# TensorE reads the second layer's expert weights in place, by a register address

## What was changed

The table `experts` is laid out anew, with the second layer (W2) first, then the first layer (W1), then the bias b1. `down` takes its moving operand from `experts` itself, at an address from a register, in place of `wbuf`. To have the expert numbers TensorE reads those of four chunks (eight values) from `chunk_tab` into registers ahead of every fourth `up`. The copies into `wbuf` leave W2 out: for a wide chunk only the two bias columns are left, for a narrow one W1 and the bias.

```diff
-LEFT_OUT = {CJ: HID, 1: 0}
+PE_BATCH = 4
+LEFT_OUT = {CJ: HT * P + HID, 1: HT * P}
...
             def up(c):
                 t, m = c % 2, c % BUFS
...
+                if c == 0:
+                    pe.wait_ge(s_exp, 16 * EXPERT_LOADS)
+                    pe.wait_ge(s_tbm, 16)
+                if c == EARLY:
+                    pe.wait_ge(s_tbm, 32)
+                if c % PE_BATCH == 0:
+                    n = min(PE_BATCH, CHUNKS - c)
+                    _, v = nc.values_load_multi_w_load_instructions(
+                        chunk_tab[0:1, 4 * c:4 * (c + n)].rearrange("o (c v) -> o c v", v=4)[:, :, 1:3],
+                        [mybir.EngineType.PE])
+                    chosen.extend(nc.s_assert_within(
+                        e, 0, E - 1, skip_runtime_bounds_check_because="the table holds numbers of experts") for e in v)
                 pe.wait_ge(s_w, c + 1)
...
-                            last = pe.matmul(ps_h[t][s][:, h, 0:P], wbuf[:, m, s, h * P:(h + 1) * P],
+                            last = pe.matmul(ps_h[t][s][:, h, 0:P], wbuf[:, m, s, (HT + h) * P:(HT + h + 1) * P],
                                              xsT_narrow[:, t], start=True, stop=True)
...
                             last = pe.matmul(ps_y[t][:, j], gT[:, t, s, h, j * P:(j + 1) * P],
-                                             wbuf[:, m, s, HID + h * P:HID + (h + 1) * P],
+                                             experts[:, bass.ds(chosen[2 * c + s], 1), h * P:(h + 1) * P]
+                                             .rearrange("p o c -> p (o c)"),
                                              start=s + h == 0, stop=s + h == HT)
...
-                if skip:
+                if tiles(c) == CJ:
```

More of the change, by code:

```diff
@@ L381, in _ @@
             sp.dma_start(b2b[:, :, :], b2[None, :, :].to_broadcast([P, E, P])).then_inc(s_exp, 16)
-            sp.dma_start(experts[:, :, 0:HID], W1.rearrange("e d h -> d e h")).then_inc(s_exp, 16)
+            sp.dma_start(experts[:, :, HT * P:HT * P + HID], W1.rearrange("e d h -> d e h")).then_inc(s_exp, 16)
             for k in range(HT):
-                sp.dma_start(experts[:, :, HID + k * P:HID + (k + 1) * P],
+                sp.dma_start(experts[:, :, k * P:(k + 1) * P],
                              W2[:, k * P:(k + 1) * P, :].rearrange("e h d -> h e d")).then_inc(s_exp, 16)
-                sp.dma_start(experts[:, :, HID + HT * P + k], b1[:, k * P:(k + 1) * P].rearrange("e h -> h e"),
+                sp.dma_start(experts[:, :, PACK - HT + k], b1[:, k * P:(k + 1) * P].rearrange("e h -> h e"),
                              allow_slow_non_contiguous=True).then_inc(s_exp, 16)
@@ L447, in _ @@
                 g += n
-            pool.tensor_copy(w1_hl[:, :, 0], experts[:, :, 0:HID]).then_inc(s_b2, 1)
+            pool.tensor_copy(w1_hl[:, :, 0], experts[:, :, HT * P:HT * P + HID]).then_inc(s_b2, 1)
             pool.wait_ge(s_b2, 1)
-            pool.tensor_tensor(w1_hl[:, :, 1], experts[:, :, 0:HID], w1_hl[:, :, 0].bitcast(F32), ALU.subtract)\
+            pool.tensor_tensor(w1_hl[:, :, 1], experts[:, :, HT * P:HT * P + HID], w1_hl[:, :, 0].bitcast(F32), ALU.subtract)\
                 .then_inc(s_b2, 1)
@@ L1198, in chunk_transpose @@
                 last.then_inc(s_psxs, 1)
+            chosen = []
             def up(c):
```

## The computation

```python
B, S, D, E, H, K = (4, 2048, 128, 8, 256, 2)
...
gate_scores = x @ Wg + bg
_, idx = jax.lax.top_k(gate_scores, K)
mask = jax.nn.one_hot(idx, E, dtype=x.dtype).sum(axis=-2)
...
h = jax.nn.gelu(jnp.einsum('td,edh->teh', xf, W1) + b1[None], approximate=False)
y = jnp.einsum('teh,ehd->ted', h, W2) + b2[None]
out = jnp.einsum('ted,te->td', y, mf)
...
x = x + _L0_gnn_ref(_layernorm(x, axis=-1), adj, ...)
x = x + _L0_ffn_ref(_layernorm(x, axis=-1), ...)
```

## Where the time went without the edit

| | before |
|---|---|
| median of 3 runs | 524.09 us (523.4 to 524.36) |
| the profiled execution's own time | 526.07 us |
| its span | 524.0 us |
| TensorE busy (matmul) | 466.9 us, 89% |
| VectorE busy | 394.0 us, 75% |
| ScalarE busy | 351.0 us, 67% |
| GpSimd busy | 297.7 us, 57% |

### Its profile

One profiled execution on the slowest core, in us unless ns is written; L12 is line 12 of the kernel. 1 busy time (PEld: TensorE's weight loads), 2 busy tenths in 40 slices (PEclk: granted clock), 3 DMA queues, 4 the chain that ended last, 5 costly groups with the idle time before them and its releaser, 6 DMA issues.

```text
span 524.0 us, 13703 instructions
## 1 busy us (share of the span) xinstructions
PE 466.9 (89%) x3750; PEld 426.5 (81%) x3750; DVE 394.0 (75%) x1701; ACT 351.0 (67%) x911; POOL 297.7 (57%) x303
## 2 busy tenths in 40 slices
PE   4959999999999966678999989999999999999994
PEld 3747888888888856678999889889989989889884
DVE  3599999999999977677666676766766767666752
ACT  4546777777876735266777767767767767767763
POOL 0282776777776773775556455455555455455553
PEclk9998999999999989899999999999999999999998
DMA  8796454454543321222222212222212122122110
GB/s 223 205 331 210 151 154 153 149 154 145 163 150 110 94 74 37 74 83 67 74 68 73 59 53 72 63 64 68 64 60 77 56 68 68 49 63 68 52 38 5
DMA packets 66748, 52.27 MB, mean 100 GB/s; under 512 B 10521, under 2 KB 62371, under 8 KB 66673
## 3 DMA queue, kind: packets, MB, share of 16 engines
q1 hardware_dynamic: 56576, 34.19, 23.4%
q0 software_dynamic: 9088, 17.07, 9.0%
q10 hardware_dynamic: 1008, 0.14, 0.2%
HBM read 30.53 MB, written 22.66 MB: 101 GB/s over the span
## 4 chain that ended last, share of the span: by engine, by line
PE 51%; DVE 23%; issue 10%; DVEq 7%; SPq 4%; ACT 4%; DMA 1%; POOL 0%; POOLq 0%; ACTq 0%
PE bank L1220 13%; PE bank L1234 12%; DVEq L937 6%; PE bank L1139 5%; PE bank L1154 4%; PE bank L1164 4%; PE bank L1147 4%; DVE xs L954 4%; DVE xb L969 3%; PE bank L1120 2%; PE bank L1128 2%; DVE xsT L989 1%; DVE row L659 1%; PE bank L1215 1%; PE bank L1197 1%
## 5 line engine op out<-in xcount | busy, mean ns | idle before, releaser
L469 POOL DMA_INDIRECT out_rows<-ob,out_ids x156 | 158.5, 1016 | 136.3 <-DVE ob L1000 97.7
L548 ACT ACTIVATE gT<-bank,wbuf 128x256 f32<-128x256 f32 (+1 forms) x368 | 132.5, 443 | 82.3 <-PE bank L1220 44.2
L460 POOL DMA_INDIRECT rows_by_group<-row,pos x128 | 123.8, 967 | 63.4 <-issue 39.1
L1234 PE MATMUL bank<-wbuf,gT 128*128 128x128 f32 x1248 | 154.3, 275 | 0.4 <-ACT gT L548 0.4
L1234 PEld LDWEIGHTS bank<-wbuf,gT 128*128 128x128 f32 x1248 | 146.9, 192 | 0.6 <-ACT gT L548 0.6
L1220 PE MATMUL bank<-xsT,w1buf 128*128 128x256 f32 x768 | 106.5, 288 | 11.2 <-DVE xsT L989 9.2
L1220 PEld LDWEIGHTS bank<-xsT,w1buf 128*128 128x128 f32 x768 | 95.2, 190 | 18.5 <-issue 17.8
L944 DVE CAST w1buf<-w_hl 128x512 fp32r x64 | 28.1, 440 | 60.7 <-issue 60.7
L499 ACT ACTIVATE gz<-xin,bias,rstd 128x128 f32<-128x128 f32 x128 | 52.3, 480 | 1.8 <-DVE bias L649 1.8
L954 DVE TENSOR_SCALAR xs<-rows 128x128 f32<-128x128 f32 x156 | 49.5, 368 | 0.0
L969 DVE SCALAR_TENSOR_TENSOR xb<-rows,b_pair 128x128 f32<-128x128 f32 x156 | 48.3, 342 | 0.0
(11 more groups left out here) (146 smaller groups left out, 676.5 us busy)
## 6 DMA issues: line engine op xcount, KB each, us to landing
rows<-rows_by_group SPq DMA_DIRECT2D x64, 132.0 KB
xin<-in_x SPq DMA_DIRECT2D x32, 256.0 KB
ain<-in_adj SPq DMA_DIRECT2D x32, 256.0 KB, 3.8
rows_by_group<-pad_rows SPq DMA_DIRECT2D x4, 924.0 KB, 7.5
out_rows<-ob,out_ids POOLq DMA_INDIRECT x156, 2.4
rows_by_group<-row,pos POOLq DMA_INDIRECT x128
rows<-rows_by_group SPq DMA_DIRECT2D x28, 66.0 KB
experts<-in_L_ffn_W SPq DMA_DIRECT2D x1, 1024.0 KB, 8.5
```

The costliest lines, as they stand in the source:

```text
L460: pool.indirect_dma_start(rows_dram, bass.IndirectOffsetOnAxis(ap=pos[:, pair % 4, g:g + 1], axis=0), row[:, r, b, E:E + ROW], None).then_ ...
L469: pool.indirect_dma_start(out, bass.IndirectOffsetOnAxis(ap=out_ids[:, m, j:j + 1], axis=0), ob[:, m, j], None, bounds_check=TOKENS - 1, o ...
L548: last = act.activation(gT[:, t, s, h, 0:size], ps_h[t][s][:, h, 0:size], ACT.Gelu, bias=wbuf[:, m, s, PACK - HT + h:PACK - HT + h + 1])
L1234: last = pe.matmul(ps_y[t][:, j], gT[:, t, s, h, j * P:(j + 1) * P], wbuf[:, m, s, HID + h * P:HID + (h + 1) * P], start=s + h == 0, stop= ...
```

## On the chip

Change in run time: +4.9%.

The changed kernel takes 549.62 us as a median of 4 runs (545.51 to 553.46), against 524.11 us before. The ratio is 1.0488 with a 95% interval from 1.0404 to 1.0572, so it is 25.5 us slower. The profiled execution is the slowest of the four: it took 553.46 us, with a span of 551.4 us.

A forecast was written before the change was run, and what follows sets the result against it. The prediction took TensorE as the bound in the expert stage, with VectorE second at nearly its pace. It summed 524 - 10 (shorter copies) + 18 (loads) + 2 (addresses) = 534 us, range 510 to 560.

The forecast's parts named there:

- VectorE's relief: Shorter copies into `wbuf` free 16 us of VectorE; on TensorE's path this was taken to return 10 us.
- the two sides of the sum: Expert stage: 10 us returned by shorter VectorE copies, against 18 us of loads and 2 us of addresses on TensorE's queue.
- Exposure of the loads: TensorE's 23 batches of register loads ahead of `up`: 0.8 us of each not hidden, 18 us in all.
- Addresses: Register addresses for 624 matmuls on TensorE: 0.1 to 0.2 us each, nearly hidden under matmul passes, 2 us in all.
- The strongest way to the other side: TensorE's loads and addresses run ahead under queued matmuls; only VectorE's 10 us show, for 514 us; chance of faster 0.36.

## Looking back

### Why the direction was right and the amount was wrong

The main cause is a register load that TensorE's queue can't hide. Eight expert numbers ahead of every fourth chunk are one load instruction of 2.06 us (the median of 23). The matmuls queued ahead of it cover only a part, and TensorE stands for the rest: its idle time ahead of the first layer went from 15.1 to 42.1 us. With a load ahead of the first chunk alone, whose registers all later chunks use again, the kernel took 517.72 us instead of 549.62 us.

- **That TensorE's queue and VectorE's relief are the two sides of the sum: right.** TensorE was busy 168.9 of 180 us in the steady part of the expert stage, so what is added to its queue and isn't hidden lands on the time.
- **Exposure of the loads, put at 0.8 us for a batch and 18 us in all: this is the step that failed.** The prediction took 4.1 us for eight loads one by one at VectorE's price, and lowered that to 0.8 us because they are issued together, without checks, and partly behind queued matmuls; no row gave the size of that cut. They are one instruction, but each number in it keeps its price: two took 0.535 us, four 1.036 us and eight 2.057 us, about 0.26 us each. And the queued matmuls hid only 1.05 us of a load (median of 22). With all but the first load taken away the kernel was 31.9 us faster, or 1.45 us for each of the 22.
- **The clock was left out of the sum.** After a gap of 1.87 us the granted clock was 0.50 between 319.4 and 322.6 us, and a chunk's first layer took 2.44 us for 1.66. TensorE's granted clock in the three windows from 300 to 480 us is 0.97, where it was 1.00. This is the smaller part of the loads' cost. Against the kernel with one load, the expert stage of the changed kernel is 31.9 us longer by the traces; 26.4 us of that is idle time and 5.5 us slower matmuls. With loads of four numbers the clock stood at 1.00 from 240 to 500 us, and the kernel still took 531.39 us.
- **VectorE's relief, put at 10 us: too large.** Without the later loads it was 523.54 - 517.72 = 5.8 us. The work taken off VectorE was overrated too, at 16 us: 0.2 us for each wide chunk came from a mean of 354 ns that mixes wide and narrow copies. By shape, the wide copy fell from 318 to 167 ns and the narrow one from 435 to 299 ns, 32.5 - 19.1 = 13.4 us together. Beside loads of eight the relief can't be told from noise: with the copies put back to their old width the kernel took 549.32 us.
- **Addresses, put at 2 us since they hide under the matmuls: nothing speaks against it.** An address operation takes TensorE's sequencer 46 ns and a pass of the second layer about 124 ns. All 368 of them are in the kernel that loads two numbers ahead of each chunk, and that one is 4.4 us slower than with a single load (where 16 are left), for addresses and loads together. With fixed addresses and no register the time was 518.06 us, the same as with registers loaded once.
- **The strongest way to the other side, that the loads run ahead under queued matmuls: right in kind, but only for a short load.** With loads of two numbers (0.535 us) the kernel took 522.16 us, ratio 0.9979 (0.9959 to 1.0). TensorE's sequencer did run ahead, by 0.4 to 1.5 us in the changed kernel. ScalarE's load, from which the argument was taken, is of one number and 0.28 us long.

The price of a load stood in the trace of before, in the rows of VectorE's own sequencer (least, median and greatest duration in ns):

```profile
L937 DVEq TENSOR_LOAD <-chunk_tab x184: 297/301/546, 185.9 to 510.1; - x184
L937 DVEq FUSED_REGOPS  x184: 190/190/212, 186.5 to 510.4; - x184
L937 DVEq SEQ_ASSERT  x184: 23/23/35, 186.7 to 510.7; - x184
```

Two of each are the 1.03 us ahead of VectorE's first copy. Eight loads without any check are 8 x 301 ns = 2.4 us by these rows, so 0.8 us exposed would have needed 1.6 us of them hidden.

With the sizes as measured the sum is 524 - 6 + 32 = 550 us. It has to come out, for both terms are measured from the same run with one load; what it shows is the size of each. That 549.62 us lies inside the stated range of 510 to 560 us says little for the working, for the added cost was 25.5 us where 10 us were forecast.

### What to carry to other kernels

Price a register load by the number of values in it and by how far ahead the engine's sequencer can be at that place, not by the number of instructions: cutting 184 values from loads of eight into loads of two moved the time from 549.6 to 522.2 us with the same total spent in loads (47 and 49 us). When the profile blames a wait on an engine that has become lighter, look at the rows of the waiting engine's own sequencer before believing it. And an engine that is the second limit can return less than it is freed of (5.8 us of 13.4 us here), and less still once the first limit has gaps of its own.

### What the runs showed of the hardware

- A load from the table into TensorE's registers takes time in proportion to its numbers: 0.535, 1.036 and 2.057 us (medians) for two, four and eight, in one instruction each. ScalarE's load of one took 276 ns, VectorE's 301 ns.
- TensorE's sequencer began such a load while earlier matmuls still ran, so one of 0.53 us left no gap at 409.4 us, and one of 2.15 us left a gap of 1.87 us at 316.9 us. At none of the 23 loads of eight did a matmul from behind the load start before its end.
- In a stage that is otherwise dense the clock was at its lower level behind four gaps of 1.85 to 1.88 us (0.50 from 319.4 to 322.6 us, and from 363.8, 449.1 and 493.5 us), and not behind one of 1.98 us at 404.2 us. With loads of two and of four the granted clock is 1.00 from 240 to 500 us.
- An operand read at a register's address ran as fast as one at a fixed address: 517.72 against 518.06 us.
